# Layer 3's last graphs in a four-layer graph network: new order on ScalarE and TensorE, other banks, one sum on VectorE

## What was changed

In the last steps (t of 64 and more) ScalarE takes the exponential right behind the copy of the turned P, and ahead of the small copy; the small copy of graph 62 moves behind the copy of graph 63's turned P. TensorE turns P of the next graph ahead of P V, and graphs 60 and 62 are turned into banks 0 and 1 instead of 4 and 5. From graph 57 on P V goes to bank 6, which the projections used until then, so that P V waits for the small copy of the graph before and the transposes back wait for VectorE's division. Batch 14's residual sum moves from GpSimd to VectorE; two of batch 13's scalings on GpSimd move behind graph 63's subtraction, with the other two. The last batch gets statistics buffers of its own, and VectorE's wait for a normalisation goes.

```diff
@@ PSUM banks
+        def attend_bank(g):
+            return bank[7] if g < GRAPHS - 7 else bank[6]
+
+        def turned(g):
+            return pair[0] if g in (GRAPHS - 4, GRAPHS - 2) else pair[2]
@@ statistics: bn, mv and ln get three buffers instead of two
@@ GpSimd, layer3(t), after the subtraction of graph t-1
                 if j == 0 and real(b - 2) and b - 2 < BATCHES - 1:
+                    if t == GRAPHS:
+                        norm_scale(3, b - 3, (b - 3) % 2, range(G))
+                        return
                     pool.wait_ge(sem("L3_on"), G * (b - 1))
                     y = y_of(3, b - 2)
                     nc.gpsimd.tensor_tensor(y[:], y[:], x_of(b - 2), ALU.add).then_inc(sem("L3_y_done"), 1)
                 if j == 3 and real(b - 2) and b - 2 < BATCHES - 1:
                     norm_pow(pool, 3, b - 2, b % 2, b // 2)
-                    norm_scale(3, b - 2, b % 2, (0, 1))
+                    if t != GRAPHS - 1:
+                        norm_scale(3, b - 2, b % 2, (0, 1))
@@ ScalarE
+            def heads_out(g):
+                act.wait_ge(sem("L3_pv_mm"), g + 1)
+                need(act, sem("L3_out_mm"), g - 1)
+                nc.scalar.copy(oT[g % 2][:], attend_bank(g)[:, 0:2 * N]).then_inc(sem("L3_oT"), 1)
+
+            def exp_of(t):
+                if graph(t):
+                    act.wait_ge(sem("L3_less_max"), t + 1)
+                    p = rows_of(t)
+                    nc.scalar.activation(p, p, ACT.Exp).then_inc(sem("L3_exp"), 1)
+
             def layer3(t):
                 g = t - 5
                 if graph(g):
                     act.wait_ge(sem("L3_pT_mm"), g + 1)
                     need(act, sem("L3_pv_mm"), g - 1)
-                    nc.scalar.copy(pT2[g % 2], pair[2]).then_inc(sem("L3_pT"), 1)
+                    nc.scalar.copy(pT2[g % 2], turned(g)).then_inc(sem("L3_pT"), 1)
+                if t >= GRAPHS:
+                    exp_of(t - 3)
...
-                if graph(g):
-                    act.wait_ge(sem("L3_pv_mm"), g + 1)
-                    need(act, sem("L3_out_mm"), g - 1)
-                    nc.scalar.copy(oT[g % 2][:], bank[7][:, 0:2 * N]).then_inc(sem("L3_oT"), 1)
-                if graph(t - 3):
-                    act.wait_ge(sem("L3_less_max"), t - 2)
-                    p = rows_of(t - 3)
-                    nc.scalar.activation(p, p, ACT.Exp).then_inc(sem("L3_exp"), 1)
+                if graph(g) and g != GRAPHS - 2:
+                    if g == GRAPHS - 1:
+                        heads_out(g - 1)
+                    heads_out(g)
+                if t < GRAPHS:
+                    exp_of(t - 3)
@@ VectorE, last_graphs(k)
-                b, s = BATCHES - 1, (BATCHES - 1) % 2
+                b, s = BATCHES - 1, 2
-                if k == 0:
-                    dve.wait_ge(sem("L3_norm_done"), BATCHES - 2)
@@ VectorE, layer3(t), ahead of last_graphs
+                if t == GRAPHS + 1:
+                    y = y_of(3, b - 2)
+                    dve.wait_ge(sem("L3_on"), G * (b - 1))
+                    nc.vector.tensor_tensor(y[:], y[:], x_of(b - 2), ALU.add).then_inc(sem("L3_y_done"), 1)
@@ TensorE
+            def turn_over(g):
+                if not graph(g):
+                    return
+                pe.wait_ge(sem("L3_exp"), g + 1)
+                if g == GRAPHS - 4:
+                    pe.wait_ge(sem("L3_max"), GRAPHS - 1)
+                else:
+                    need_or(pe, sem("L3_pT"), g - 1 if g > GRAPHS - 4 else g, sem("L2_y_done"), BATCHES - 1)
+                for i in range(2):
+                    last = transposes(turned(g)[:, cols(i, W)], rows_of(g)[:, cols(i, W)], HQ)
+                last.then_inc(sem("L3_pT_mm"), 1)
+
             def layer3(t):
                 if t >= LAP:
                     scores(t)
+                if t >= GRAPHS:
+                    turn_over(t - 4)
                 g = t - 5
                 if graph(g):
                     pe.wait_ge(sem("L3_pT"), g + 1)
-                    need(pe, sem("L3_on"), g)
+                    if g <= GRAPHS - 7:
+                        need(pe, sem("L3_on"), g)
+                    if g == GRAPHS - 7:
+                        pe.wait_ge(sem("L3_v"), BATCHES)
+                    if g > GRAPHS - 7:
+                        pe.wait_ge(sem("L3_oT"), g)
...
-                        last = mm(bank[7][HP * (h % 4):HP * (h % 4) + HP, cols(h // 4)],
+                        last = mm(attend_bank(g)[HP * (h % 4):HP * (h % 4) + HP, cols(h // 4)],
...
-                if graph(t - 4):
-                    pe.wait_ge(sem("L3_exp"), t - 3)
-                    need_or(pe, sem("L3_pT"), t - 4, sem("L2_y_done"), BATCHES - 1)
-                    for i in range(2):
-                        last = transposes(bank[4 + i], rows_of(t - 4)[:, cols(i, W)], HQ)
-                    last.then_inc(sem("L3_pT_mm"), 1)
+                if t < GRAPHS:
+                    turn_over(t - 4)
                 if graph(g):
                     pe.wait_ge(sem("L3_oT"), g + 1)
+                    if g >= GRAPHS - 7:
+                        pe.wait_ge(sem("L3_on"), g)
                     transposes(bank[7][:, 2 * N:4 * N], oT[g % 2], 2).then_inc(sem("L3_out_mm"), 1)
```

More of the change, by code:

```diff
@@ L178, in build @@
         yb = [sb(f"yb{s}", [128, W]) for s in range(4)]
-        bn = [sb(f"bn{s}", [128, G * 6]) for s in range(2)]
-        mv = [sb(f"mv{s}", [128, G * 3]) for s in range(2)]
-        ln = [sb(f"ln{s}", [128, 2 * G]) for s in range(2)]
+        bn = [sb(f"bn{s}", [128, G * 6]) for s in range(3)]
+        mv = [sb(f"mv{s}", [128, G * 3]) for s in range(3)]
+        ln = [sb(f"ln{s}", [128, 2 * G]) for s in range(3)]
         loopm = [sb(f"loopm{s}", [128, W]) for s in range(2)]
@@ L1008, in _ @@
         def _(dve):
-            for s in range(2):
+            for s in range(3):
                 nc.vector.memset(v3(mv[s][:], G)[:, :, 2:3], EPS)
```

## The computation

```python
Wh = (h @ W).reshape(b, n, H, HD).transpose(0, 2, 1, 3)
e = e1[:, :, :, None] + e2[:, :, None, :]      # e1 = Wh @ a1, e2 = Wh @ a2
e = jnp.where(mask, -jnp.inf, e)
e = jnp.where(e >= 0, e, ALPHA * e)
attn = jax.nn.softmax(e, axis=-1)
h_prime = jnp.einsum('bhij,bhjd->bhid', attn, Wh)
...
x = _layernorm(x + _L3_gnn_ref(x, adj, L3_gnn_W, L3_gnn_a), axis=-1)
```

## Baseline

| | us |
|---|---|
| median of 3 runs | 681.16 |
| runs | 678.40, 681.16, 682.18 |
| the profiled execution's own time | 679.49 |
| its span | 677.8 |
| TensorE matmul busy | 624.0 (92%) |
| VectorE busy | 567.7 (84%) |
| ScalarE busy | 524.6 (77%) |
| GpSimd busy | 512.9 (76%) |

### One profiled run, no edit

One profiled execution on the slowest core, in us unless ns is written; L12 is line 12 of the kernel. 1 busy time (PEld: TensorE's weight loads), 2 busy tenths in 40 slices (PEclk: granted clock), 3 DMA queues, 4 the chain that ended last, 5 costly groups with the idle time before them and its releaser, 6 DMA issues.

```text
span 677.8 us, 17570 instructions
## 1 busy us (share of the span) xinstructions
PE 624.0 (92%) x5965; PEld 457.3 (67%) x5994; DVE 567.7 (84%) x2452; ACT 524.6 (77%) x823; POOL 512.9 (76%) x542
## 2 busy tenths in 40 slices
PE   6999799999779999999999999879999999999984
PEld 4887578777456666666666666657766676676662
DVE  4899769999878888888888889779788888888884
ACT  2654489999778777777777776768998998998984
POOL 2577639999898687777776776668887778887786
PEclk9999999999999999999999999999999999999998
DMA  9910000000000040000000000000000001000011
GB/s 254 287 29 1 2 0 1 2 1 1 0 1 2 2 95 2 2 1 2 1 2 1 2 1 2 3 3 5 18 18 19 18 20 33 19 18 19 19 33 47
DMA packets 35925, 16.79 MB, mean 25 GB/s; under 512 B 8566, under 2 KB 35836, under 8 KB 35836
## 3 DMA queue, kind: packets, MB, share of 16 engines
q1 hardware_dynamic: 32368, 14.46, 8.4%
q10 hardware_dynamic: 3468, 1.20, 0.8%
HBM read 9.59 MB, written 4.19 MB: 20 GB/s over the span
## 4 chain that ended last, share of the span: by engine, by line
PE 65%; DVE 12%; ACT 10%; issue 7%; POOL 4%; ACTq 1%; DMA 1%; DVEq 0%; POOLq 0%
PE pair L1237 20%; PE pair L1451 5%; PE pair L1511 5%; PE quad L1400 4%; ACT arena L971 4%; PE pair L1424 2%; PE pair L1418 2%; PE quad L1294 2%; PE pair L1387 2%; PE quad L1346 2%; PE pair L1371 2%; PE pair L1430 2%; PE quad L1303 2%; PE pair L1303 2%; PE quad L1280 2%
## 5 line engine op out<-in xcount | busy, mean ns | idle before, releaser
L705 POOL TENSOR_TENSOR arena<-arena,nmx 128x1024 f32<-128x1024 f32 x64 | 121.7, 1902 | 57.0 <-DVE nmx L1151 56.8
L1237 PE MATMUL pair<-identf,arena 128*128 128x128 f32 x880 | 121.8, 280 | 0.0
L571 POOL TENSOR_SCALAR X<-yb,ln 128x128 f32<-128x128 f32 x252 | 112.5, 456 | 5.1
L1237 PEld LDWEIGHTS pair<-identf,arena 128*128 128x128 f32 x880 | 94.2, 141 | 25.3 <-issue 24.7
L738 POOL TENSOR_TENSOR arena<-arena,nmx 128x1024 f32<-128x1024 f32 x38 | 72.0, 1896 | 31.3 <-DVE nmx L1125 31.3
L564 POOL TENSOR_TENSOR ln<-ln,neghalf 128x4 f32<-128x4 f32 x63 | 65.9, 1045 | 36.3 <-DVE ln L605 36.2
L918 ACT ACTIVATE arena<-quad 128x1024 f32<-128x1024 f32 x64 | 66.5, 1039 | 25.9 <-PE quad L1354 17.7
L1151 DVE TENSOR_REDUCE nmx<-arena 128x8 f32<-128x1024 f32 x64 | 78.1, 1220 | 1.7
L1142 DVE TENSOR_TENSOR arena<-quad,mask 128x1024 f32<-128x1024 f32 x64 | 77.8, 1215 | 1.7 <-PE quad L1400 1.1
L954 ACT ACTIVATE arena<-arena 128x1024 f32<-128x1024 f32 x64 | 68.2, 1065 | 2.8 <-POOL arena L705 2.8
L1125 DVE CUSTOM_DVE_ANT_0 arena<-quad,arena 128x128 f32<-128x128 f32 x304 | 66.8, 286 | 0.0
(11 more groups left out here) (210 smaller groups left out, 1497.3 us busy)
## 6 DMA issues: line engine op xcount, KB each, us to landing
X<-in_x SPq DMA_DIRECT2D x16, 256.0 KB, 5.5
arena<-in_adj SPq DMA_DIRECT2D x16, 256.0 KB, 6.0
out<-X SPq DMA_DIRECT2D x15, 256.0 KB, 2.4
mask<-sel SPq DMA_DIRECT2D x6, 256.0 KB
mask<-eT SPq DMA_DIRECT2D x48, 6.0 KB
out<-X SPq DMA_DIRECT2D x1, 192.0 KB, 2.1
nat_all<-in_L_gnn_W ACTq DMA_DIRECT2D x2, 64.0 KB, 5.2
w<-in_L_gnn_W ACTq DMA_DIRECT2D x2, 64.0 KB, 5.7
```

Of the source, the lines that this page charges most:

```text
L571: last = nc.gpsimd.tensor_scalar(x_of(b)[:, cols(g)], y_of(L, b)[:, cols(g)], ln[s][:, g:g + 1], ln[s][:, G + g:G + g + 1], ALU.add, ALU.mult)
L705: nc.gpsimd.tensor_tensor(v3(P2[t % 3], HEADS), v3(P2[t % 3], HEADS), nmx2[t % 2][:].unsqueeze(2).broadcast_to([128, HEADS, N]), ALU.add)\
L1237: last = nc.tensor.transpose(dst[:, cols(i)], src[:, cols(i)], identf[:])
```

## Forecast, written ahead of the run

Only the last 20 us, bound by the ScalarE and TensorE hand-over chain, could move: a 2.6 us step brings the last transposes 1.85 us earlier, of which 1.2 us reaches the final store; 679.7 us predicted, between 677.3 and 682.0.

## Timing with the edit

Change in run time: -0.26%.

| | before | after |
|---|---|---|
| median, us | 679.43 | 677.68 |
| lowest to highest, 22 runs each | 678.40 to 686.97 | 676.84 to 680.04 |
| the profiled execution's own time | 679.49 | 679.33 |
| its span | 677.8 | 677.5 |
| copy of graph 59's turned P begins | 658.04 | 660.12 |

The ratio is 0.9974, with a 95% interval of 0.9961 to 0.9986: 1.8 us faster, between 0.95 and 2.65. With more runs the median of before came to 679.43 and not 681.16.

What follows compares the result with a forecast made beforehand.

Steps and rivals of the forecast that it cites:

- One chain of copy, P V, small copy, exponential, eight transposes and copy before: Layer 3's last graphs before the change: copy 1.06, P V 0.65, small copy 0.37, exponential 1.06, transposes 1.09 set the end.
- That only the last 20 us can move: Layer 3's three-microsecond step stays until graph 63's scores are done, so only the last 20 us can change.
- The step of 2.6 us: TensorE's loop in the last graphs: transposes 1.09, P V 0.65, small copy 0.37, hand-overs about 0.1, heads' transposes about 0.44.
- Graph 63's transposes back 1.85 us earlier: End of layer 3: the last heads' transposes come at 670.35 instead of 672.21.
- What VectorE and GpSimd take back: Final stage: graph 62's statistics only 1.0 us earlier, GpSimd last to wait, final store about 674.6 instead of 675.78.
- Batch 14's residual sum counted as zero on VectorE: Last steps: the sum falls into VectorE's idle time, replaces a GpSimd span, and counts as zero.
- The way to slower: P V behind transposes awaiting their exponential exposes 1.09 us in three steps: end 1.4 later, 682.6; slower by over 0.5%: 0.04.
- The forecast of no difference beyond half a per cent: Whole kernel time: within 0.5% of before, chance 0.84; faster by more 0.12, slower by more 0.04.

## Looking back

### Why the prediction was right, and where its sum was short

**The cause.** The kernel became 1.8 us faster (ratio 0.9974, 0.9961 to 0.9986) because the step of the last graphs shrank from 3.0 to 2.4 us: ScalarE's copies of the turned P of graphs 60 and 61 stand 2.37 apart instead of 2.99. It takes two parts of the change together, the exponential ahead of the small copy and the second bank pair. With the exponential alone put back behind the small copy, the stretch from graph 59's copy to the last store took 17.77 us, as long as before (17.74); with all graphs turned into one bank pair it took 18.74; with both it takes 15.45. TensorE's new order and the later small copy of graph 62 were not put back alone, and what each is worth is not shown. Moving the residual sum to VectorE brought 0.19 alone and 0.82 beside the shorter step.

**One chain of copy, P V, small copy, exponential, eight transposes and copy before.** These terms add up to 4.23 us, and the steps of before took 3.05 and 2.99. The transposes (662.72) ran beside the exponential (663.12) and are no term of it: ScalarE's own round, copy, wait for P V, small copy and exponential, filled the step. TensorE's round, copy, P V and transposes, stood close behind it. It shows in the last step of before, where no exponential was left:

```profile
668.30 0.65 PE L1511 MATMUL pair<-arena,vx 128*32 128x128 f32 x16 [1.10 <-ACT arena L971]
...
670.01 1.01 ACT L971 COPY arena<-pair 128x1024 f32<-128x1024 f32 x1 [0.62 <-PE pair L1237]
```

That step took 2.76 us. So by an estimate from these steps the exponential's new place alone could have won about 0.3 us a step in the kernel before; no run shows it.

**That only the last 20 us can move.** Right. The stretch from graph 59's copy to the last store lost 2.29 us, and came out at 15.44 again in a second profile of the changed kernel. The profiled spans, 677.8 and 677.5, hide it, since that execution of the changed kernel got there 2.08 us late. The delay goes with the lower clock: between two marks at 73 and 99 us it took 2.53 us longer than before. The kernel with the exponential put back also got there late (659.98), at a clock of 1.00; its 1.9 us were there at GpSimd's first power of all (24.15 instead of 22.29) and did not grow between the two marks.

**The step of 2.6 us.** Right in its mechanism, TensorE's loop of transposes, P V, small copy and transposes back, and the term that was mis-sized is the transposes. I added 1.09 for eight and 0.44 for two as if one group ended before the next began. They overlap: the two started at 662.48, the eight at 662.76 and P V at 663.72, so ten transposes cost 1.24 and not 1.53. The step was 2.38. The chain of waits of the kernel before had already shown such a run of ten at 1.25 us:

```profile
665.96 1.25 PE pair L1237 x10
```

**Graph 63's transposes back 1.85 us earlier.** They came 2.86 us earlier (11.31 instead of 14.17 after graph 59's copy). The copies were forecast 2.41, 2.65, 2.6 and 1.65 apart and stood 2.21, 2.37, 2.38 and 1.51 apart, which makes 0.84 us; from the last copy to these transposes it took 2.84 where 3.0 was reckoned.

**What VectorE and GpSimd take back.** Right. I said that graph 62's statistics would come forward less than graph 63's transposes and that GpSimd would be the last engine to be free. The first power of the last batch came 2.01 us earlier, the transposes 2.86; the last power found no idle time where before it found 0.20. With P V put back in bank 7 the last P V came 0.79 us later and the last store only 0.10 us. The size was short with the step: 1.0 forecast, 2.01 measured, and so 1.2 forecast for the last store, 2.29 measured.

**Batch 14's residual sum counted as zero on VectorE.** Right for its cost: it took 1.38 us there and nothing waited for it. But the forecast says nothing of what the move spares. Left on GpSimd the sum held up VectorE for 2.85 us, and the last store came 0.82 us later.

**The way to slower.** I feared that P V, now behind transposes that wait for their exponential, would expose 1.09 us in three steps and put the end 1.4 us later. In the changed kernel only the first transposes waited for their exponential, 0.26 us; from then on each was ready. The danger is real when one part is missing: with the exponential behind the small copy the transposes wait for it and a step takes 3.11 us, and with one bank pair they wait for the copy and a step takes 3.14, which makes the stretch 1.0 us longer than before.

**The time.** 679.7 was forecast and 677.68 measured, 0.4 us above the lower end of the range (677.3 to 682.0). 1.5 of the 2.0 us missed are the starting point: the forecast of 679.7 and its gain of 1.2 mean a start at 680.9, and the median of before came to 679.43 with 22 runs. The other 0.55 is the gain, 1.75 between the medians. Against the 2.29 of the last graphs the gain was 1.1 us too small. The forecast of no difference beyond half a per cent held, at 0.26%.

### What to carry to other kernels

In a pipeline that hands one tile between two in-order engines, write down for each proposed order the closed loop of waits, and sum that; look also for the loop that stands close behind it. Here the whole change gave 2.3 us in the last graphs, nothing without the exponential's new place, and a loss of 1.0 us without the second bank pair. Add two groups of matmuls on TensorE by the distance of their starts, not by their lengths. And judge a change in one stage by the time between two marks in that stage, when the executions differ by 2 us ahead of it.

### What the runs showed of the hardware

A VectorE sum of two SBUF operands (128x512) does not run beside a GpSimd operation. Timeline of the changed kernel:

```profile
662.46 1.90 POOL L744 TENSOR_TENSOR arena<-arena,nmx 128x1024 f32<-128x1024 f32 x1 [0.24 <-DVE nmx L1146]
...
663.52 1.38 DVE L1243 TENSOR_TENSOR yb<-yb,X 128x512 f32<-128x512 f32 x1
...
664.34 2.24 POOL L577 TENSOR_SCALAR X<-yb,ln 128x128 f32<-128x128 f32 x4
```

And of the kernel with one bank pair, where the sum starts beside the first scaling:

```profile
664.68 2.16 POOL L577 TENSOR_SCALAR X<-yb,ln 128x128 f32<-128x128 f32 x4
...
664.83 0.84 DVE L1243 TENSOR_TENSOR yb<-yb,X 128x512 f32<-128x512 f32 x1
```

In the first the subtraction ends at 664.36 and the sum at 664.90, 0.54 later. The kernel before with the sum moved has 1.19 us (663.50 to 664.69, the subtraction until 664.15), again 0.54 behind. With one pair it takes 0.84, and ends at 665.67, 0.54 behind the first of the four scalings (664.68 to 665.13). Whenever it started, in all six profiles with the sum on VectorE it ended 0.54 to 0.55 us after the GpSimd operation that it met. GpSimd pays in turn: the scaling that met the sum took 0.88 or 0.89 us instead of 0.45, and in the changed kernel the four took 2.24. The Trainium skill, page "SBUF — State Buffer", section "SBUF: two separate sides", calls the port pair of the two engines an exclusive lock for which the loser fully blocks, among others for a VectorE operation with two SBUF inputs against a GpSimd operation that reads SBUF. The trace agrees, with the 0.54 us. If 0.54 us is the sum's own work, an estimate from these ends, a sum that seems to move into VectorE's idle time costs 0.3 to 0.8 us more there (0.84 less 0.54, 1.38 less 0.54); here nothing waited for it.
